# Where VectorE's three halvings and the projection chunks stand in a fused attention and feed-forward kernel

## The edit

On VectorE, `halve_first(t - 1)` moves from the middle of a period to its end; `halve_second` and `halve_third` of that group move into the next period, ahead of the subtraction, on either side of `scale_v`. The places of `sums` and `recip` move from 48 and 50 steps after the base to 57 and 58. The chunks, which stood 13 steps apart from step 576, now come two per group from group 26 on, at 3 steps before and 8 steps after its base; their evictions have places of their own at 9 before and 11 after, and the spill after each fourth one a place 8 steps behind the chunk.

```diff
--- before.py
+++ after.py
@@ -117,8 +117,8 @@
 
 
 D_EXP = 12
-D_SUM = 48
-D_RZ = 50
+D_SUM = 57
+D_RZ = 58
 D_ACC = 83
 D_PROJ = 112
 D_NEAR = 124
@@ -173,12 +173,15 @@
     return L_0 + L_D * k if k < 4 else STEPS * NBH + 12 + 40 * (k - 4)
 
 
-Q_SLOT = 36
 N_X = 48
-
-
-def chunk_step(X):
-    return STEPS * Q_SLOT + 13 * (X - N_X)
+CHUNK_T = 26
+PH = (-3, 8)
+PHE = (-9, 11)
+
+
+def chunk_step(X, phase=PH):
+    i = X - N_X
+    return base(CHUNK_T + i // 2) + phase[i % 2]
 
 
 NRING = 7
@@ -207,7 +210,8 @@
 Q_T = table(LAST, lambda x: Q_STEP[x], range(N_X))
 QE_T = table(LAST, lambda x: Q_STEP[x] + 1, range(0, N_X, 2))
 CH_T = table(LAST, chunk_step, range(N_X, 4 * N_X))
-CHE_T = table(LAST, lambda X: chunk_step(X) + 2, range(N_X, 4 * N_X))
+CHE_T = table(LAST, lambda X: chunk_step(X, PHE), range(N_X, 4 * N_X))
+SPILL_T = table(LAST, lambda X: chunk_step(X) + 8, range(N_X + 3, 4 * N_X, 4))
 
 
 def build_program():
@@ -506,9 +510,8 @@
                         load_x(ti + 2)
                 if c == 12 and 2 <= u < NU + 2 and u % 2 == 0:
                     store_fuse(u // 2 - 1)
-                for X in CHE_T[S]:
-                    if X % 4 == 3:
-                        spill(X // 4)
+                for X in SPILL_T[S]:
+                    spill(X // 4)
                 if n_sub < NS and base(8 * (n_sub - 1) - 1) + 18 <= S:
                     load_kq(n_sub)
                     n_sub += 1
@@ -921,8 +924,13 @@
                     n_max = 13
                 if t < NG:
                     multiply(t)
+                if 0 <= t - 2 < NG:
+                    halve_second(t - 2, n_max)
                 if 0 <= t - 3 < NG:
                     scale_v(t - 3)
+                if 0 <= t - 2 < NG:
+                    halve_third(t - 2)
+                    n_l3 = t - 1
                 if t < NG:
                     while n_q < N_X and Q_STEP[n_q] <= S + 2:
                         evict_q(n_q)
@@ -937,12 +945,8 @@
                 if n_xn < n_ln and ln_step(n_xn) + 24 <= S + 9:
                     apply_norm(n_xn)
                     n_xn += 1
-                if 0 <= t - 1 < NG:
-                    halve_first(t - 1)
                 if 0 <= t - 3 < NG:
                     weigh(t - 3)
-                if 0 <= t - 1 < NG:
-                    halve_second(t - 1, n_max)
                 while n_fuse < NP and STEPS * (2 * n_fuse + 2) + F_LAG <= S + 8:
                     fuse_math(n_fuse)
                     n_fuse += 1
@@ -956,8 +960,7 @@
                     apply_norm(n_xn)
                     n_xn += 1
                 if 0 <= t - 1 < NG:
-                    halve_third(t - 1)
-                    n_l3 = t
+                    halve_first(t - 1)
                 s = t // 8 + 1
                 if s < NS and t % 8 == 4:
                     k_high(s, n_l3)
```

## The program it belongs to

```python
xn = layernorm(x)                                  # [4, 4096, 2048]
# attention, within each token, over its 32 channels of 64 numbers
xc = xn.reshape(N, L, 32, 64)
q, k, v = split(einsum('nlck,cki->nlci', xc, Wqkv) + bqkv, 3)
attn = softmax(einsum('nlcd,nled->nldce', q, k) / 8, axis=-1)
ctx = einsum('nldcm,nlcd->nldm', attn, v)
s = einsum('nlck,ko->nlco', ctx.transpose(0, 1, 3, 2), Wout) + bout
# feed-forward, weights int8 with one scale per column
g = silu(down(silu(gate(xn)) * up(xn)))            # 2048 -> 8192 -> 2048
y = x + s * g
```

## Where the time went without the edit

| | before |
|---|---|
| median of three runs | 2974.67 us (2973.14 to 3059.21) |
| profiled execution, its own time | 2972.25 us |
| its span, slowest core | 2970.7 us |
| TensorE busy | 2899.2 us, 98% |
| VectorE busy | 2679.1 us, 90% |
| ScalarE busy | 2121.5 us, 71% |
| DMA queues, share of 16 engines | 53.3% + 20.9% |
| chain that ended last | PE 81%, DVE 7%, DMA 5%, ACT 3% |

### Profiler output for the unedited kernel

The page is one execution under the profiler, slowest core; times in us unless marked ns, Lnnn a source line. Parts: engine busy times, 40 slices in busy tenths (PEclk is TensorE's granted clock), DMA queues, the critical chain, the costliest instruction groups (busy, mean ns, idle before and its releaser), DMA issues.

```text
span 2970.7 us, 40882 instructions; the slowest of 8 cores (2958.1 to 2970.7 us)
## 1 busy us (share of the span) xinstructions
PE 2899.2 (98%) x14496; PEld 1314.3 (44%) x14496; DVE 2679.1 (90%) x2606; ACT 2121.5 (71%) x2115; POOL 476.5 (16%) x680
## 2 busy tenths in 40 slices
PE   6899999999999999999999999999999999999999
PEld 2344444444444444444444444444444444444444
DVE  4899999999999999999999999999999999999812
ACT  5778889898899889988887888885554554555411
POOL 0011111111111111111111111112222222222210
PEclk9999999999999999999999999999999999999999
DMA  8766558777766677766665666679889989999876
GB/s 235 234 179 183 139 153 202 186 185 175 174 166 165 152 177 171 172 143 146 142 155 126 156 147 155 147 201 276 241 269 325 263 247 333 272 260 288 267 211 205
DMA packets 242439, 595.77 MB, mean 201 GB/s; under 512 B 19648, under 2 KB 111808, under 8 KB 226752
## 3 DMA queue, kind: packets, MB, share of 16 engines
q0 software_dynamic: 97056, 400.09, 53.3%
q1 hardware_dynamic: 144464, 192.97, 20.9%
q10 hardware_dynamic: 720, 0.10, 0.0%
HBM read 225.05 MB, written 83.89 MB: 104 GB/s over the span
## 4 chain that ended last, share of the span: by engine, by line
PE 81%; DVE 7%; DMA 5%; issue 4%; ACT 3%; SPq 0%; DVEq 0%; POOL 0%; ACTq 0%; POOLq 0%
PE pb L1059 25%; PE pb L1023 25%; PE pb L1025 25%; PE pb L1093 3%; PE pb L1073 2%; DMA wring<-wd_pk 2%; ACT E_b L656 1%; DVE E_b L839 1%; DVE E_b L830 1%; PE pb L1016 1%; DMA fin<-s_d 1%; DVE bst L716 1%; DVE z L847 1%; DMA fuse_d<-gs 1%; DVE z L856 1%
## 5 line engine op out<-in xcount | busy, mean ns | idle before, releaser
L1023 PE MATMUL pb<-xn,wring 128*128 128x512 bf16 x4096 | 1559.2, 381 | 6.8 <-DMA wring<-wgu_pk 4.3
L1025 PE MATMUL pb<-xn,wring 128*128 128x512 bf16 x4096 | 1558.6, 381 | 0.0
L656 ACT ACTIVATE E_b<-E_b 128x4096 bf16<-128x4096 bf16 x256 | 924.2, 3610 | 27.3 <-DVE E_b L839 26.6
L1023 PEld LDWEIGHTS pb<-xn,wring 128*128 128x128 bf16 x4096 | 401.6, 98 | 499.0 <-issue 57.6
L1025 PEld LDWEIGHTS pb<-xn,wring 128*128 128x128 bf16 x4096 | 401.9, 98 | 447.7 <-issue 5.5
L830 DVE TENSOR_TENSOR E_b<-qkv 128x4096 bf16<-128x4096 bf16 x256 | 584.9, 2285 | 11.1 <-PE pb L1093 10.6
L839 DVE TENSOR_TENSOR E_b<-E_b,smax 128x4096 bf16<-128x4096 bf16 x256 | 584.7, 2284 | 0.1
L887 DVE TENSOR_TENSOR E_b<-E_b,u_b 128x4096 bf16<-128x4096 bf16 x256 | 584.7, 2284 | 0.1
L1059 PE MATMUL pb<-xn,wring 128*128 128x512 bf16 x2320 | 517.8, 379 | 3.1 <-DMA wring<-wd_pk 3.1
L1059 PE MATMUL pb<-xn,wqkv_b 128*128 128x512 bf16 x1776 | 397.2, 379 | 2.8 <-ACT us L621 1.6
L847 DVE TENSOR_TENSOR z<-E_b 128x2048 bf16<-128x2048 bf16 x256 | 312.1, 1219 | 75.9 <-ACT E_b L656 75.9
(11 more groups left out here) (69 smaller groups left out, 1732.4 us busy)
## 6 DMA issues: line engine op xcount, KB each, us to landing
E_b<-E_b POOLq DMA_DIRECT2D x328, 512.0 KB, 5.7
wring<-wgu_pk POOLq DMA_DIRECT2D x88, 1024.0 KB, 5.7
wring<-wd_pk POOLq DMA_DIRECT2D x145, 512.0 KB, 6.7
wqkv_b<-wd_pk POOLq DMA_DIRECT2D x111, 512.0 KB, 7.0
fuse_d<-gs SPq DMA_DIRECT2D x128, 256.0 KB, 4.9
xn<-fuse_d SPq DMA_DIRECT2D x16, 2048.0 KB, 13.9
qkv<-qkv_d SPq DMA_DIRECT2D x124, 256.0 KB, 6.9
qkv_d<-fin SPq DMA_DIRECT2D x48, 512.0 KB, 5.2
```

Source lines behind the costliest of these rows:

```text
L656: e.activation(ev, ev, AF.Exp)._wait_ge(v_msub, t + 1).then_inc(a_exp, 1)
L1023: e.matmul(pb[2 * (u % 2)][:, 0:TT], wring[:, w + c * 128:w + (c + 1) * 128], rv, start=(c == 0), stop=(c == CH - 1))
L1025: o = e.matmul(pb[2 * (u % 2) + 1][:, 0:TT], wring[:, w + (CH + c) * 128:w + (CH + c + 1) * 128], rv, start=(c == 0), stop=(c == CH - 1))
```

## Expected

The prediction took TensorE to bound the kernel where the change acts. It summed 2974.7 - 3 (early) - 1 (chunks) to about 2971 us, range 2960 to 2988 us, with a 0.93 chance of staying within 2%.

## Timing with the edit

About level: a run takes 0.21% more time than it did.

| | before | after |
|---|---|---|
| median, 14 runs each | 2976.07 us | 2984.06 us |
| ratio, with its 95% interval | 1 | 1.0021 (1.0012 to 1.0029), about 6 us |
| profiled execution, its own time | 2972.25 us | 2983.67 us |
| its span, slowest core | 2970.7 us | 2982.1 us |

What follows compares the result with a forecast made beforehand.

Steps and rivals of the forecast that it cites:

- TensorE bounds, and only its waiting can be won: TensorE, busy 249.17 of 250 us from 600 us; winnable waits: 19.7 us before transposes, 1.6 before chunks, 1.5 before gate/up matmuls.
- The first halving's wait goes, and turns into slack: VectorE's 75.9 us wait for ScalarE's exponential, over 39 of 256 groups, mostly goes; from 600 us on it becomes slack.
- Earlier work gives 3 of 19.7 us back to the transposes: Early part, transposes waiting for ScalarE's evictions: earlier work on VectorE wins an estimated 3 us of 19.7.
- The sums are asked for nine steps later: Sums on TensorE come nine steps later in each group; stated without any cost in us.
- Each exponential starts 1 us later, up to 79 us: Rival: later exponential delays ScalarE's evictions, TensorE waits 1.1 us in 72 two-chunk groups, 3054 us; slower by over 2%: 0.05.
- Chunks end earlier, which nothing waits for: Projection chunks of later tiles, two per group, end earlier with nothing waiting for them; the sum takes off 1 us.

## Looking back

### Why the prediction was wrong

Losses by stretch are differences between common marks of two traces (loads of weights that the same matmul releases), as means over eight cores with two standard errors.

**The cause.** What made the kernel slower is that the sums and the reciprocal had to move later (from 48 and 50 to 57 and 58 steps behind a group's base) to let the halvings move. On the old kernel these two numbers alone, with halvings and chunks untouched, gave a ratio of 1.0061 (1.0020 to 1.0103), against 1.0021 (1.0012 to 1.0029) for the whole change. Of its loss, 4.7 ± 2.3 us arise between 83 and 316 us, beside normalisation and transposes, and 2.8 ± 0.3 us between 1371 and 1955 us, in the steady part (gate and up matmuls, no chunks); the two places alone lose 5.7 ± 2.4 and 2.4 ± 0.4 us there. Their ratio is held down by scatter of the kernel it is taken against; by the marks they lose 25.7 us, or 0.9%.

**"TensorE bounds, and only its waiting can be won": right.** It was busy for 1047.2 us between 316 and 1371 us as before (mean of eight cores 1047.3), and the whole change moved the time by 0.21%.

**"The first halving's wait goes, and turns into slack": half right.** It fell from 75.9 to 0.7 us. But it did not turn into slack: VectorE waited 123.7 us for the reciprocal before the scaling, where it had waited 14.2 us. A wait taken from one place of an in-order program came back at the next thing ScalarE owed. The two late places alone, with no halving moved, already took the first halving's wait down to 20.2 us and gave the scaling 109.5. The idle time itself is no measure of the loss: 39.5 of the 123.7 us lie behind 1955 us, where no time was lost.

**"Earlier work gives 3 of 19.7 us back to the transposes": wrong, and the sign with it.** The transposes' wait for ScalarE rose from 19.7 to 23.8 us on the slowest cores. The prediction took VectorE's order for what sets the evictions there; the runs put the loss on what stands ahead of what in ScalarE's program. With the first 26 groups alone put back to the old halvings and places, the early loss shrank to 1.2 ± 1.3 us and the kernel to 1.0004 (0.9994 to 1.0013).

**"The sums are asked for nine steps later": the step that failed.** It stood there as a fact without a price. It had two.

The first is paid early. At the later places that were tried, the first reciprocals no longer come ahead of the evictions, so that a table load of 1.28 us, at 54 and 55 the reciprocal too, stands just ahead of an exponential (3.6 us) that the next tokens' statistics wait for. On core 7 VectorE's wait for these statistics was 1.6 us before and 4.3 us after. Moving the places to 54 and 55 only, on the old kernel, brought the early loss in full (7.9 ± 2.0 us). With the places left at 57 and 58 but the exponential three steps later, the statistics stood ahead of it, the wait was 1.3 us and the early loss was gone (-0.3 ± 1.7 us). That the places make the loss is shown, and that it goes with the statistics' place behind that exponential is borne out by this run, which moved every exponential and not that one alone. The share of the table load was not isolated.

The second is paid in the steady part. On the old kernel it lost 2.4 ± 0.4 us with 57 and 58, 0.6 ± 0.4 us with 54 and 55; on the changed one 2.8 ± 0.3 and 0.2 ± 0.3 us. So the last three steps are what costs there. One reason lies in the trace: with 58 the reciprocal of 34 of the 56 groups there stands behind the exponential of the group two later, 3.6 us long, and in the changed kernel VectorE waits for those 0.64 us each on average over the eight cores, for the other 22 only 0.17 us. But this crossing is not shown to be the whole of it, as the changed kernel with the exponential three steps later had no crossing and still lost 2.2 ± 0.7 us there. How VectorE's wait reaches TensorE is seen only in part: of the 1.8 us that TensorE waits in the steady part on the slowest core, 1.1 us are sums that wait for the third halving; before, it waited 0.9 us and for no halving.

**"Each exponential starts 1 us later, up to 79 us": the right engine, but not this reason.** With second and third halving behind the subtraction and everything three steps later the kernel took 1.0247 (1.0232 to 1.0263), so saving that microsecond did not pay for the lateness. The exponential's wait for the subtraction did grow, from 26.6 to 64.6 us, but TensorE's wait before the chunks, from which the 79 us were to come, was 1.6 us before and 1.1 us after. How much the halvings' order costs by itself stays open: at the old places the sums would wait for the third halving, and no run separates the two.

**"Chunks end earlier, which nothing waits for": right, with something missed.** Alone they gave 1.0001 (0.9989 to 1.0014); the 1 us that the sum took off for them had no reason given and is within that interval. But they seem to mend what the later places break beside them. Between 316 and 1371 us the places alone lost 15.9 ± 2.1 us, places and new halvings with the old chunks 2.9 ± 1.5 us, all three 0.1 ± 1.1 us. So the new halvings took back most of this damage and the new chunks probably the rest, and the prediction, which summed parts, had no term for that. Most of the 15.9 us are seen in the trace: TensorE waited 11.6 us for evictions of chunks, against 1.6 us before.

**The range** (2960 to 2988 us) held the 2984.06 us measured, the direction did not hold. That the range held is luck as far as the reasons go: its slower side was meant for an exponential that holds up the chunks, and the loss came from elsewhere.

### What to carry to other kernels

When work is moved on one engine, list what has to move on the others to allow it, and price each of those by what it lands behind in its own in-order program: here nine and eight steps for two short operations made the kernel slower, although 75 us of another wait went with them. An idle time that vanishes in one row should be looked for in the next operation that waits for the same engine. Parts of a schedule change need not add up (here the two places alone lost 15.9 us in the middle, the whole change 0.1 us): test the enabling part alone first.

### What the runs showed of the hardware

Where functions of two tables alternate on ScalarE, the table load stands ahead of whichever operation comes first after the switch. The loads by line of the kernel before, with silu (L626), reciprocal (L648) and exponential (L656):

```profile
L626 ACT ACT_TABLE_LOAD x128 | 164.2, 1283 | 2.3
L648 ACT ACT_TABLE_LOAD x92 | 118.0, 1283 | 1.6
L656 ACT ACT_TABLE_LOAD x46 | 59.0, 1283 | 0.8
```

And of the kernel after, silu (L629), exponential (L659) and reciprocal (L651):

```profile
L629 ACT ACT_TABLE_LOAD x128 | 164.2, 1283 | 2.2
L659 ACT ACT_TABLE_LOAD x96 | 123.2, 1283 | 1.7
L651 ACT ACT_TABLE_LOAD x41 | 52.6, 1283 | 0.7
```

The number of loads is the same (284 over all lines), but there are 51 fewer ahead of the short reciprocal and 50 more ahead of the long exponential. Ahead of the reciprocal they often stood in idle time: before, ScalarE waited for the sums there in 101 of 256 groups, 330.0 us in all. The Trainium skill (ScalarE: Activation LUTs, "What ACT_TABLE_LOAD costs") states 1283 ns for a load, which the trace has to the nanosecond, and a drain of about 1380 ns with it. The trace shows no such gap here: on core 7 of the changed kernel the eviction at 115.32 us ended at 116.00, the load ran from 116.02 to 117.30, and the exponential started at 117.31. For this kernel a switch is priced at 1.3 us.
